# Half-gathered last chunks, a products tile of its own, and a last step that leaves VectorE, in a three-layer graph network

## The chip, the cores and the metric

The kernel runs on one core of a Trainium2 chip. The metric is the device time of one execution in microseconds. The figure quoted for the kernel before is the median of three runs. One further execution was profiled; its rows are quoted further down. Five engines of the core appear in the rows: PE (TensorE matmuls; PEld is its weight load), DVE (VectorE), ACT (ScalarE), POOL (GpSimd) and SP (SyncE). A name with a q behind it (DVEq, SPq) is the engine's sequencer, which reads the instruction stream, does register work, branches and waits, and hands instructions to the engine.

## What is computed

Two graph networks run one after the other on 6250 nodes with 256 features and 100000 edges: two pre-norm attention layers with 8 heads and a feed-forward part, then one layer with 4 heads whose keys get a vector added that depends on the edge's type. Cut to what matters:

```python
# layers 0 and 1 (8 heads of 32)
xn = layernorm(h) * g + b
q, k, v = xn @ wq + bq, xn @ wk + bk, xn @ wv + bv
scores = (q[dst] * k[src]).sum(per head) * scale       # per edge and head
attn = segment_softmax(scores, dst)
h = h + segment_sum(attn * v[src], dst) @ wo + bo
h = h + gelu(layernorm(h) @ w1 + b1) @ w2 + b2
# layer 2, "typed" (4 heads of 64)
mod_k = K[src] + 0.2 * rel_w[edge_type]
w = segment_softmax((Q[dst] * mod_k).sum(per head) / 8, dst)
x = segment_sum(w * V[src], dst) @ Wo + bo + node_features
out = x_in + (x - mean(x)) / sqrt(var(x) + eps) * gamma + beta
```

## The kernel before

A preparation (0 to 547 us of the profile) sorts the nodes by degree and computes keys, values and queries of layer 0. Then the three layers run one after the other, each a loop over 49 blocks of 128 nodes. A node of a block sits on its own partition, and its edges are taken slot by slot: slot s of the block holds the s-th edge of each of the 128 nodes. Keys and values of a slot (128 rows of 512 floats) are fetched by one indirect DMA that POOL issues. Four slots make a chunk (`CH`), six chunks a round (`CPS`); a block has as many chunks as its fullest node needs, and only the two fullest blocks need a second round. `kv` holds two rounds. `block_row` holds two words per block: the chunks of its last round and the number of earlier rounds. Each engine reads both at every block (`Blocks.next`, lines 395 to 405). The nine lightest blocks run first, then the others from the fullest down. In order: one block of 2 chunks, eight of 3, one of 8, one of 7, five of 6, fifteen of 5, eighteen of 4; 218 chunks, or 872 gathers, per layer.

What each engine does for a block b, in the order of its queue:

- POOL: `gather_nodes` (layers 0 and 1), `scatter` of an older block's result, then `gather_round` (1246): per chunk it waits until PE has used up the buffer (`used`) and until VectorE has passed the landing of the same chunk one round ago (`taken`), and issues four gathers.
- VectorE: waits for chunk 0, reads the block's words, `start` (1426), then `scores` (1298): per chunk the landing, the product with the query, in place in `kv` (`products`, 1313 to 1317), and for the chunk before it the sums per head (`head_sums`, 1319 to 1326). In the typed layer `add_relation` (1307) comes ahead of the product, in place too. `head_sums(c)` waits for product c by the semaphore `mul`. Then `maxima` (1364 to 1378), `second` for block b-2 (1478), residual and moments of block b-1 (1452 to 1465), the sum of the weights (1382), `scales` of block b-1 (467 to 471, waits for ACT's square root), `even_out` (1406) and `weigh` (1417), which multiplies the values of each chunk by the weights.
- In the typed layer `second` is the last step: four VectorE instructions (1483 to 1489) that multiply the normed row by `gamma`, add `beta` and the input row, and leave it in `rec_out` for the scatter.
- PE: projections and, in layers 0 and 1, the feed-forward part of older blocks; in the typed layer `relation_rows` for the next round; then `sums` (1839): four matmuls of a slot's values with the identity per chunk, in a loop over the chunks, each chunk once it is weighed.
- ACT: exponentials (`exp_round`, 1652), the square root (`deviation`, 463, which loads another table first), the copies between PE's steps. In the typed layer its order is `typed_iteration` (1755).
- SP: loads of slot indices, records and weights (1126 on).

The VectorE instructions of a chunk follow each other without a wait on the one just ahead:

```python
def next_chunk(c):
    if c: landed(c)
    if typed:
        if c: products(c - 1)
        add_relation(c)
    else: products(c)
    if c: head_sums(c - 1)
```

Of the kernel before, what the change touches and what calls it, by code (L numbers as in the profile page):

```python
# [8 lines left out]
I32 = mybir.dt.int32  # L9
BF16 = mybir.dt.bfloat16  # L10
# [19 lines left out]
KMAX = NB + E // W  # L30
TYPES = 64
# [41 lines left out]
class Passed:  # L73
# [7 lines left out]
    def wait(self):  # L81
        self.eng.reg_add(self.count, self.count, self.by)
        self.eng.wait_ge(self.semaphore, self.eng.snap(self.count, min_val=1))
# [19 lines left out]
def build(nc, x, src, dst, edge_type_64, w, out):  # L103

    with ExitStack() as ctx:
# [17 lines left out]
        block_table = dram("block_table", [NB, 2], I32)  # L123
# [3 lines left out]
        node_rows = node_table.rearrange("(b p) c -> b p c", p=P)[:, :, 0:1]  # L127
        rec_by_node = dram("rec_by_node", [NPAD, 4 * D])
        rec_dram = {l: dram(f"rec_dram{l}", [NB, P, 4 * D]) for l in (1, 2)}
        bias_dram = dram("bias_dram", [3, 15, D], BF16)  # L130
# [22 lines left out]
        block_row = sb("block_row", [1, NB * 2], I32)  # L153
# [7 lines left out]
        w_qkv = [sb(f"w_qkv{l}", [P, KD, 3 * D]) for l in range(3)]  # L161
# [9 lines left out]
        B_IN, B_QKV, B_O, B_2, B_ALL = 0, D, 10 * D, 13 * D, 15 * D  # L171
# [5 lines left out]
        gamma = sb("gamma", [P, D])  # L177
        beta = sb("beta", [P, D])
# [14 lines left out]
        prod = sb("prod", [P, D])  # L193
        acc = sb("acc", [P, D])
# [25 lines left out]
        ps_t = pb("ps_t", [P, 512])[:, 0:D].rearrange("p (c n) -> p c n", c=KD)  # L220
# [48 lines left out]
        bt_out = carve(2, I32)  # L269
# [72 lines left out]
        def whole_rows(vector):  # L342
            return vector.rearrange("(a n) -> a n", a=1).broadcast_to([P, D])

# [8 lines left out]
        bias_loads.append(bias_load(B_O + 2 * D, w["L1_gnn_bo"]))  # L353

# [3 lines left out]
        for c, k in enumerate("kvq"):  # L358
# [6 lines left out]
        ]  # L365
        later_loads = [
            (gamma[:], whole_rows(w["L1_gnn_gamma"])),
            (beta[:], whole_rows(w["L1_gnn_beta"])),
# [11 lines left out]
        for c, k in enumerate("kvq"):  # L380
            later_loads.append((w_qkv[2][:, :, c * D:(c + 1) * D], of_rows(w[f"L1_gnn_W{k}"])))
        later_loads.append((w_o[2][:], of_rows(w["L1_gnn_Wo"])))


        class Blocks:
# [9 lines left out]
            def next(self, b):  # L395

                def word(c, lo, hi):
                    sl = slice(2 * b + c, 2 * b + c + 1) if isinstance(b, int) else bass.ds(2 * b + c, 1)
                    return self.eng.value_load(block_row[0:1, sl], min_val=lo, max_val=hi)  # L399
                last, earlier = word(0, 1, CPS), word(1, 0, KMAX)  # L400
# [6 lines left out]
        class Later:  # L407
# [7 lines left out]
            def next(self, b):  # L415
                at = 2 * b + 1
                sl = slice(at, at + 1) if isinstance(b, int) else bass.ds(at, 1)
                earlier = self.eng.value_load(block_row[0:1, sl], min_val=0, max_val=KMAX - NB)
# [80 lines left out]
        with nc.Block() as block:  # L499
# [151 lines left out]
            def _(dve):  # L651
# [124 lines left out]
                def block_sizes():  # L776
# [300 lines left out]
        for l in range(3):  # L1077
# [46 lines left out]
            with nc.Block() as block:  # L1124
                @block.sync
                def _(sp):
                    if not typed:
                        sp.dma_start(w_1, of_rows(w["L0_gnn_w1"][l])).then_inc(s["wload"], 16)
                        sp.dma_start(w_2, of_rows(w["L0_gnn_w2"][l])).then_inc(s["wload"], 16)
                    looked_up, scored = Passed(sp, s["to_exp"]), Passed(sp, s["scaled"])  # L1130
# [76 lines left out]
                def _(pool):  # L1207
# [38 lines left out]
                    def gather_round(u, k, chunks_left):  # L1246
                        def gather(c):
# [4 lines left out]
                            for slot in range(c * CH, (c + 1) * CH):  # L1252
                                pool.indirect_dma_start(  # L1253
                                    kv[:, u * W + slot, :], None, kv_dram[l],
# [755 lines left out]
```

## Time and profile before

| | us |
|---|---|
| median of 3 runs (lowest to highest) | 4607.15 (4606.88 to 4612.92) |
| the profiled execution, device time | 4605.05 |
| its span, first to last instruction | 4603.3 |
| layer 0, layer 1, layer 2 (from the clearing of the semaphores between the layers) | 1320, 1328, 1408 |

The profiled execution lies 2 us under the median, and 1.75 us lie around its span. Every stage is a loop over blocks, so what counts is an engine's time per block against the block's period. Blocks of one size follow each other, so a stretch of the profile that holds only blocks of one size gives the period, and the idle time before an engine's instructions shows what it waited for there. An engine is the limit of a stretch if it has no gap in it other than those that each of its own instructions needs.

### The profile page before, as it was taken

What the parts mean: (1) busy time and instruction counts of PE and PEld (TensorE: products, weight loads), DVE (VectorE), ACT (ScalarE), POOL (GpSimd) and SP (SyncE); (2) the same over time, 40 slices, a digit from 0 to 9 for tenths busy, and PEclk for the clock granted to TensorE, in tenths of its full rate; (3) what the DMA queues carried; (4) which work ended last, traced back from release to release, by engine and by line L of the source; (5) the groups of instructions that cost most, each with busy time, mean ns of one, the idle gap of its engine ahead of it and who ended that gap; (6) DMA issues with size and microseconds to landing.
All of it is one profiled execution on the core that took longest, in us unless ns stands there. A gap on an engine that the chain in (4) does not pass through costs nothing. (4 is left out here: it accounts for less than half of the span.)

```text
span 4603.3 us, 97104 instructions
## 1 busy us (share of the span) xinstructions
PE 3569.8 (78%) x17128; PEld 2650.4 (58%) x17129; DVE 3561.1 (77%) x5459; ACT 1888.6 (41%) x4208; POOL 2960.7 (64%) x2969
## 2 busy tenths in 40 slices
PE   8876488788889999497888889997765666667675
PEld 6533166566667777365666667775554555455554
DVE  6733177788888887477888888884888999999897
ACT  3443144334444554253344445554443333333433
POOL 0044167777777775466777777773667777777774
PEclk9888689889999999798899999998777677777777
DMA  3363577777778886577777788883666766676663
GB/s 116 153 186 106 124 216 215 223 234 239 237 237 243 243 244 175 181 224 213 243 241 241 242 244 250 252 249 122 184 175 180 206 203 202 200 205 190 196 188 114
DMA packets 384184, 935.89 MB, mean 203 GB/s; under 512 B 143507, under 2 KB 156265, under 8 KB 384118
## 3 DMA queue, kind: packets, MB, share of 16 engines
q0 software_dynamic: 232080, 751.31, 55.7%
q1 hardware_dynamic: 151720, 183.05, 12.1%
q10 hardware_dynamic: 318, 0.84, 0.0%
q14 instruction: 48, 0.39, 0.0%
q8 instruction: 18, 0.29, 0.0%
HBM read 791.89 MB, written 143.30 MB: 203 GB/s over the span
## 5 line engine op out<-in xcount | busy, mean ns | idle before, releaser
L1253 POOL DMA_INDIRECT kv<-kv_dram,idx x2616 | 2584.5, 988 | 929.7 <-issue 735.0
L1848 PE MATMUL ps_acc<-kv,ident 128*128 x5232 | 1336.8, 420 | 61.7 <-DVE kv L1422 49.8
L1848 PEld LDWEIGHTS ps_acc<-kv,ident 128*128 128x128 f32 x5232 | 1104.4, 214 | 318.2 <-issue 143.2
L1317 DVE TENSOR_TENSOR kv<-kv,ps_q 128x1024 f32 x654 | 785.1, 1213 | 166.2 <-DMA kv<-kv_dram,idx 131.0
L1322 DVE TENSOR_REDUCE sc<-kv 128x32 f32 (+2 forms) x654 | 783.8, 1210 | 14.8 <-DVE kv L1317 13.1
L1422 DVE TENSOR_TENSOR kv<-kv,ps_q x654 | 753.2, 1214 | 2.8 <-DVE sm L1546 2.8
L1641 ACT COPY agg<-ps_acc 128x256 f32<-128x256 f32 x147 | 54.7, 372 | 1222.7 <-PE ps_acc L1851 838.6
L1842 PE MATMUL ps_acc<-acc_scaled,ident 128*128 128x256 f32 x306 | 139.9, 551 | 361.6 <-DVE acc_scaled L1386 361.6
L1899 PE MATMUL ps_big<-xnaT,w_ffn 128*128 128x128 f32 x3136 | 374.4, 278 | 2.8 <-ACT xnaT L1706 2.8
L1899 PEld LDWEIGHTS ps_big<-xnaT,w_ffn 128*128 128x128 f32 x3136 | 358.2, 192 | 14.7 <-issue 3.5
L1912 PE MATMUL ps_w<-w_ffn,shared 128*128 128x256 f32 x1568 | 364.6, 386 | 0.1
L488 PE MATMUL ps_kv<-w_qkv,xnbT 128*128 128x512 f32 x588 | 326.2, 682 | 0.0
L1912 PEld LDWEIGHTS ps_w<-w_ffn,shared 128*128 128x128 f32 x1568 | 289.8, 190 | 47.3 <-ACT shared L1713 0.3
L1309 DVE TENSOR_TENSOR kv<-kv,w_ffn x218 | 265.6, 1218 | 29.5 <-issue 29.5
L1842 PEld LDWEIGHTS ps_acc<-acc_scaled,ident 128*128 128x128 f32 x306 | 64.3, 261 | 378.4 <-DVE acc_scaled L1386 378.2
L1650 ACT ACT_TABLE_LOAD x94 | 120.6, 1283 | 340.5 <-DVE sm L1377 339.5
L476 PE MATMUL ps_t<-ident,xna 128*128 128x128 f32 x294 | 71.3, 329 | 225.8 <-ACT xna L1718 181.3
L1713 ACT ACTIVATE shared<-ps_big,b 128x128 f32<-128x128 f32 x784 | 217.6, 375 | 5.8 <-PE ps_big L1899 3.9
L631 POOL DMA_INDIRECT node_table<-kv x49 | 47.6, 971 | 250.8 <-DVE kv L751 236.2
L1217 POOL DMA_INDIRECT kv_dram<-rec_out,scatter_to x98 | 100.3, 1024 | 159.7 <-issue 157.2
L476 PEld LDWEIGHTS ps_t<-ident,xna 128*128 128x128 f32 x294 | 35.6, 156 | 276.1 <-ACT xna L1718 223.5
L488 PEld LDWEIGHTS ps_kv<-w_qkv,xnbT 128*128 128x128 f32 x588 | 109.7, 207 | 119.4 <-issue 119.4
(223 smaller groups left out, 4853.2 us busy)
## 6 DMA issues: line engine op xcount, KB each, us to landing
rec_dram<-rec_out SPq DMA_DIRECT2D x98, 512.0 KB, 4.3
rec_in<-rec_dram SPq DMA_DIRECT2D x98, 512.0 KB, 5.3
kv<-kv_dram,idx POOLq DMA_INDIRECT x2616, 3.8
rec_by_node<-rec_in SPq DMA_DIRECT2D x49, 512.0 KB
windows<-kv SPq DMA_DIRECT2D x49, 384.0 KB, 2.4
kv_dram<-rec_in SPq DMA_DIRECT2D x49, 256.0 KB
rec_out<-in_x SPq DMA_DIRECT2D x48, 128.0 KB
w_ffn<-in_L_gnn_w SPq DMA_DIRECT2D x4, 1024.0 KB, 6.4
```

What stands on the lines that cost most here:

```text
L488: mm = nc.tensor.matmul(to, ofT[:, c, :], wt[:, c, a:z], start=False, stop=(c == KD - 1))
L1253: pool.indirect_dma_start(kv[:, u * W + slot, :], None, kv_dram[l], bass.IndirectOffsetOnAxis(ap=idx[:, u, slot:slot + 1], axis=0)).then_i ...
L1309: nc.vector.tensor_tensor(at, at, rel_of(k, c).unsqueeze(2).broadcast_to([P, CH, H, DH]), ALU.add).then_inc(s["relk"], 1)
L1317: nc.vector.tensor_tensor(at, at, q, ALU.mult).then_inc(s["mul"], 1)
L1322: nc.vector.tensor_reduce(scw[:, slice(c * CH * H, (c + 1) * CH * H) if isinstance(c, int) else bass.ds(c * (CH * H), CH * H)].rearrange(" ...
L1422: nc.vector.tensor_tensor(at, at, wt.unsqueeze(3).broadcast_to([P, CH, H, DH]), ALU.mult).then_inc(s["weighted"], 1)
L1650: nc.scalar.copy(ps_query, flat(rec_in[:, one(b % RING), AT_Q:AT_Q + D])).then_inc(s["query"], 1)
L1713: nc.scalar.activation(gT[:, f, :], ps_big[:, f // 4, (f % 4) * P:(f % 4 + 1) * P], ACT.Gelu, bias=b_1[:, l, f:f + 1]).then_inc(s["g"], 1)
L1842: nc.tensor.matmul(ps_acc[:, 0:D], ident[:], acc_scaled[:], start=True, stop=False, skip_group_check=True)
L1848: mm = nc.tensor.matmul(ps_acc[:, 0:D], ident[:], at[:, :, slot, :].rearrange("p a d -> p (a d)"), start=False, stop=False, skip_group_che ...
L1899: mm = nc.tensor.matmul(to, w_1[:, c, f * P:(f + 1) * P], xnaT[:, c, :], start=(c == 0), stop=(c == KD - 1))
L1912: mm = nc.tensor.matmul(to, gT[:, f, :], w_2[:, f, :], start=False, stop=(f == KF - 1))
```

## The change

A third word per block, the number of half chunks (two slots) of the last round, is computed in the preparation (seven more small VectorE instructions in `block_sizes`) and read by POOL, VectorE and PE at every block. POOL gathers only the first half of a block's last chunk where the second half has no edge (not for chunk 0 of a round). VectorE waits for as many landed rows, by registers; PE sums only the slots that were gathered. VectorE still works four slots wide, over stale slots too, and so no longer in place: products (and, typed, key plus relation) go to a tile `work` of two chunks. A chunk's product may overwrite its place in `work` only when the sums per head of the chunk two before are done, hence a new wait. The typed last step becomes: PE transposes the normed row, ACT scales it by `gamma` on the way out of PSUM, PE adds `beta` (as a bias row), the row itself and the input row in PSUM, ACT copies the result to `rec_out`. To make room, layer 2's projection weights share layer 0's tile and are loaded at the start of layer 0.

```diff
-        block_table = dram("block_table", [NB, 2], I32)
+        block_table = dram("block_table", [NB, WORDS], I32)      # WORDS = 3
...
+        w_qkv = [sb(f"w_qkv{l}", [P, KD, 3 * D]) for l in range(2)]
+        w_qkv.append(w_qkv[0])
+        work = sb("work", [P, 2, CH * D])
...
+        def block_word(eng, b, c, lo, hi):
+            at = WORDS * b + c
+            sl = slice(at, at + 1) if isinstance(b, int) else bass.ds(at, 1)
+            return eng.value_load(block_row[0:1, sl], min_val=lo, max_val=hi)
+        def halves_of(eng, b):
+            return block_word(eng, b, 2, 1, 2 * CPS)
...  (block_sizes)
+                    ceil_div(b0[:, 5:6], b0[:, 0:1], CH // 2)
+                    step(nc.vector.tensor_scalar(b0[:, 6:7], b0[:, 3:4], -1.0, -float(2 * CPS), ALU.add, ALU.mult))
+                    step(nc.vector.tensor_tensor(b0[:, 5:6], b0[:, 5:6], b0[:, 6:7], ALU.add))
+                    nc.vector.tensor_copy(bt_out[0:NB, 2:3], b0[:, 5:6])
...  (SP, start of layer 0)
+                        for to, of in next_qkv:
+                            sp.dma_start(to, of).then_inc(s["wload"], 16)
...  (POOL, gather)
-                            for slot in range(c * CH, (c + 1) * CH):
+                            if c == 0:
+                                rows(c, range(CH))
+                                return
+                            rows(c, range(c * CH, c * CH + CH // 2))
+                            with pool.If(halves_left > 2 * c + 1):
+                                rows(c, range(c * CH + CH // 2, (c + 1) * CH))
+                                pool.nop()
...  (VectorE)
+                            dve.reg_alu(rows_due, halves, 2 * c, ALU.subtract)
+                            dve.reg_alu(rows_due, rows_due, 2, ALU.min)
+                            dve.reg_alu(rows_in, rows_due, 1, ALU.max)
+                            dve.reg_mul(landed_by, rows_in, LANDED // 2)
+                            landings[c].wait(landed_by)
...
-                            nc.vector.tensor_tensor(at, at, q, ALU.mult).then_inc(s["mul"], 1)
+                            nc.vector.tensor_tensor(worked(c), worked(c) if typed else chunk_of(k, c, 0), q,
+                                                    ALU.mult).then_inc(s["mul"], 1)
...  (next_chunk)
-                                landed(c)
+                                landed(c, halves)
+                            if c >= 2:
+                                dve.wait_ge(s["score"], chunk0 + c - 1)
+                                settle(dve)
...  (second; called only if not typed now)
-                            nc.vector.tensor_copy(scatter_to[:, one(b % OUT_RING)], flat(node_rank[:, one(b), 0:1]))
-                            step(nc.vector.tensor_tensor(xna[:], xna[:], gamma[:], ALU.mult))
-                            nc.vector.tensor_tensor(xnb[:], beta[:], x_in, ALU.add).then_inc(s["outx"], 1)
-                            nc.vector.tensor_tensor(flat(to[:, :, 0:D]), xna[:], xnb[:], ALU.add).then_inc(s["recq"], 1)
...
-                            scores(b, k, chunk0, filled, beside)
+                            scores(b, k, chunk0, filled, halves_of(dve, b), beside)
...  (ACT; turn_out(b - 1) ahead of start(b + 1), finish(b - 2) behind it)
+                    def turn_out(b):
+                        act.wait_ge(s["xT1"], b + 1)
+                        for c in range(KD):
+                            ins = nc.scalar.activation(xnaT[:, c, :], ps_t[:, c, :], ACT.Copy, scale=gamma[:, c:c + 1])
+                    def finish(b):
+                        nc.scalar.copy(scatter_to[:, one(b % OUT_RING)], flat(node_rank[:, one(b), 0:1]))
+                        act.wait_ge(s["outx"], b + 1)
+                        nc.scalar.copy(flat(rec_out[:, one(b % OUT_RING), 0:D]), ps_out).then_inc(s["recq"], 1)
...  (PE)
+                            with pe.If(filled > 1):
+                                whole_chunks(filled - 1)
+                            pe.wait_ge(s["weighted"], chunk0 + filled)
+                            add(filled - 1, range(CH // 2 - 1))
+                            with pe.If(halves > filled * 2 - 1):
+                                add(filled - 1, range(CH // 2 - 1, CH)).then_inc(s["used"], 1)
+                            with pe.Else():
+                                add(filled - 1, range(CH // 2 - 1, CH // 2)).then_inc(s["used"], 1)
...
+                    def out_sums(b):
+                        pe.wait_ge(s["xTs1"], b + 1)
+                        bias(ps_out, B_OUT)
+                        for c in range(KD):
+                            nc.tensor.matmul(ps_out[:, c * P:(c + 1) * P], xnaT[:, c, :], ident[:], ...)
+                        nc.tensor.matmul(ps_out, ident[:], flat(rec_in[:, one(b % RING), AT_X:AT_X + D]), ...)
...  (iteration; turn_hidden(b - 1) now in the typed layer too)
+                        if exists(b - 2) and typed:
+                            out_sums(b - 2)
-                            sums(k, chunk0, filled)
+                            sums(k, chunk0, filled, halves_of(pe, b))
```

## Rows read from the trace of the kernel before

**Rows 1.** First line of the page.

```profile
span 4603.3 us, 97104 instructions
```

**Rows 2.** Busy times by layer: stretch, us, then per engine busy us (instructions), clock.

```profile
547.50:1867.30 1319.80, 1125.35 (x5327) 852.81 (x5327) 1022.95 (x1511) 567.10 (x1281) 926.61 (x970) 0.92 0.76 225
1867.30:3195.70 1328.40, 1123.57 (x5327) 851.96 (x5327) 1042.95 (x1560) 578.91 (x1330) 928.63 (x970) 0.92 0.75 228
3195.70:4603.30 1407.60, 915.00 (x4739) 711.37 (x4739) 1229.49 (x1727) 535.25 (x1056) 995.13 (x921) 0.72 0.63 187
```

**Rows 3.** Same view, stretches of equal blocks: PE, PEld, DVE, ACT, POOL, clock.

```profile
833.76:999.40 165.64, 130.95 (x578) 98.78 (x578) 129.73 (x175) 57.47 (x130) 125.42 (x133) 0.84 0.79 236
1025.50:1414.10 388.60, 339.61 (x1581) 259.23 (x1580) 315.93 (x448) 161.50 (x364) 294.75 (x309) 0.93 0.80 238
1437.90:1802.50 364.60, 339.45 (x1677) 257.45 (x1676) 306.73 (x464) 182.82 (x416) 276.52 (x290) 0.99 0.82 243
3540.70:3679.60 138.90, 84.56 (x427) 66.77 (x426) 127.82 (x166) 42.71 (x84) 108.43 (x101) 0.71 0.68 201
3738.10:4120.10 382.00, 249.32 (x1294) 195.50 (x1293) 356.81 (x483) 138.86 (x273) 298.85 (x274) 0.74 0.69 202
4145.00:4552.80 407.80, 284.75 (x1457) 220.33 (x1457) 367.24 (x530) 170.89 (x336) 292.57 (x273) 0.74 0.64 191
```

**Rows 4.** Groups by line, POOL, 1025.5 to 1414.1: busy, mean ns, idle before.

```profile
L1253 POOL DMA_INDIRECT kv<-kv_dram,idx x281 | 266.4, 948 | 85.6 <-issue 79.5 <-DMA node_at<-node_table 2.1 <-PE ps_acc L1848 2.1
```

**Rows 5.** Groups by line, DVE, the same stretch (14 blocks).

```profile
L1317 DVE TENSOR_TENSOR kv<-kv,ps_q 128x1024 f32 x70 | 83.9, 1215 | 38.5 <-DMA kv<-kv_dram,idx 33.7 <-issue 4.9
```

**Rows 6.** Groups by line, DVE, 833.8 to 999.4 (5 blocks).

```profile
L1317 DVE TENSOR_TENSOR kv<-kv,ps_q 128x1024 f32 x30 | 36.0, 1215 | 24.1 <-DMA kv<-kv_dram,idx 22.2 <-issue 1.9
```

**Rows 7.** Groups by line, DVE, 1437.9 to 1802.5 (16 blocks).

```profile
L1436 DVE TENSOR_TENSOR prod<-rec_in,ps_q 128x256 f32<-128x256 f32 x16 | 6.7, 420 | 12.9 <-issue 12.9
```

**Rows 8.** Groups by line, DVE, 602.4 to 743.8 (7 blocks of 3 chunks).

```profile
L1494 DVE TENSOR_TENSOR rec_out<-h,ps_w 128x256 f32 (+1 forms) x7 | 2.9, 421 | 9.0 <-PE ps_w L1912 9.0
```

**Rows 9.** Timeline, DVE, layer 0: start us, us, instruction, idle before it.

```profile
1553.07 2.35 DVE L1317 TENSOR_TENSOR kv<-kv,ps_q 128x1024 f32 x2 [0.35 <-issue]
1555.34 1.21 DVE L1322 TENSOR_REDUCE sc<-kv 128x32 f32 x1
1556.47 1.21 DVE L1317 TENSOR_TENSOR kv<-kv,ps_q 128x1024 f32 x1
```

**Rows 10.** Timeline, DVE, layer 2, one block of four chunks.

```profile
4298.78 1.23 DVE L1309 TENSOR_TENSOR kv<-kv,w_ffn  x1 [0.83 <-issue]
...
4311.69 1.22 DVE L1322 TENSOR_REDUCE sc<-kv  x1 [0.24 <-DVE kv L1317]
...
4313.77 0.26 DVE L1377 TENSOR_TENSOR sm<-sm,mrun 128x100 f32<-128x100 f32 x1
4313.97 0.15 DVE L1483 COPY scatter_to<-node_rank  x1
...
4315.70 0.41 DVE L1454 TENSOR_TENSOR h<-rec_in,ps_t_w 128x256 f32<-128x256 f32 x1
...
4317.51 0.16 DVE L469 RECIPROCAL rs<-sd 128x1 f32<-128x1 f32 x1
```

**Rows 11.** Groups by line, ACT, 4145.0 to 4552.8 (16 blocks).

```profile
L465 ACT ACT_TABLE_LOAD x16 | 20.5, 1283 | 0.3
...
L465 ACT ACTIVATE sd<-mv,eps_col 128x1 f32<-128x1 f32 x16 | 4.7, 295 | 13.8 <-DVE mv L1465 13.8
```

**Rows 12.** Chain of waits, layer 2: VectorE's sequencer reading a block's two words.

```profile
4321.25 0.06 DVEq L399
...
4322.02 0.06 DVEq L399
```

**Rows 13.** SP's issue of a weight load at a layer's start (ns).

```profile
L1128 SPq DMA_DIRECT2D w_ffn<-in_L_gnn_w x1: 386/386/386, 547.5 to 547.5; - x1
```

**Rows 14.** Groups by line, DVE, 3540.7 to 3679.6 (4 blocks, layer 2).

```profile
L1317 DVE TENSOR_TENSOR kv<-kv,ps_q 128x1024 f32 x24 | 29.1, 1213 | 4.3 <-DMA kv<-kv_dram,idx 4.2
```

More of the change, by code:

```diff
@@ L30 @@
 KMAX = NB + E // W
+WORDS = 3
 TYPES = 64
@@ L79, in __init__, with wait @@
         eng.reg_mov(self.count, 0)
-    def wait(self):
-        self.eng.reg_add(self.count, self.count, self.by)
+    def wait(self, by=None):
+        self.eng.reg_add(self.count, self.count, self.by if by is None else by)
         self.eng.wait_ge(self.semaphore, self.eng.snap(self.count, min_val=1))
@@ L395, in next @@
             def next(self, b):
[L397 to L400, printed above, removed]
+                last, earlier = block_word(self.eng, b, 0, 1, CPS), block_word(self.eng, b, 1, 0, KMAX)
                 before = [self.eng.snap(reg, min_val=0, max_val=most)
@@ L1244, in gather_nodes, with gather_round, rows @@
                         pick(pool, b % RING, do, range(RING))
-                    def gather_round(u, k, chunks_left):
+                    def gather_round(u, k, halves_left):
+                        def rows(c, slots):
+                            for slot in slots:
+                                pool.indirect_dma_start(
+                                    kv[:, u * W + slot, :], None, kv_dram[l],
+                                    bass.IndirectOffsetOnAxis(ap=idx[:, u, slot:slot + 1], axis=0)).then_inc(
+                                        kv_sem[c], 16)
                         def gather(c):
@@ L1292, in chunk_of, with landed, worked, scores @@
                         return chunks[:, one((k % 2) * CPS + c), :, z * D:(z + 1) * D].rearrange("p a s d -> p (a s) d")
-                    def landed(c):
-                        landings[c].wait()
+                    def landed(c, halves=None):
+                        if halves is None:
+                            landings[c].wait()
+                        else:
+                            dve.reg_alu(rows_due, halves, 2 * c, ALU.subtract)
[3 more added lines that the diff above has]
+                            landings[c].wait(landed_by)
                         dve.sem_inc(s["taken"], 1)
-                    def scores(b, k, chunk0, filled, meanwhile=lambda: None):
+                    def worked(c):
+                        return work[:, one(c % 2), :].rearrange("p a (s d) -> p (a s) d", d=D)
+                    def scores(b, k, chunk0, filled, halves, meanwhile=lambda: None):
                         q = ps_query.unsqueeze(1).broadcast_to([P, CH, D])
@@ L1472, in row_free @@
                                 settle(dve)
-                                if not typed:
-                                    stored.wait()
-                                    settle(dve)
+                                stored.wait()
+                                settle(dve)
                                 dve.nop()
@@ L1532, in second_part @@
                         def second_part():
-                            if exists(b - 2):
+                            if exists(b - 2) and not typed:
                                 second(b - 2)
@@ L1569, in iteration @@
                         else:
-                            if exists(b - 2):
+                            if exists(b - 2) and not typed:
                                 settle(dve)
@@ L1838, in _, with sums @@
                 def _(pe):
-                    def sums(k, chunk0, filled):
+                    def sums(k, chunk0, filled, halves=None):
                         pe.wait_ge(s["scaled"], k + 1)
@@ L1958, in iteration @@
                             next_q(b - 3)
-                        if exists(b - 1) and not typed:
+                        if exists(b - 1):
                             turn_hidden(b - 1)
```

108 lines of the change are left out of this document (63 added, 45 removed).

## The prediction

> **What bounds the kernel now.** The span is 4603.3 us [rows 1], the profiled execution 4605.05 us, the median 4607.15 us: the sum below is made against the profiled execution, and 2 us are added at the end. First read the busy times by layer: layers 0 and 1 take 1320 and 1328 us, with PE at 85%, VectorE at 78% and POOL at 70%; layer 2 takes 1408 us with VectorE at 87% [rows 2]. No engine is full, so next read stretches of equal blocks [rows 3]. In layer 0 a period is 165.64/5 = 33.1 us with six chunks, 388.6/14 = 27.76 us with five and 364.6/16 = 22.79 us with four; in layer 2 it is 34.7, 29.38 and 25.49 us (138.9/4, 382/13, 407.8/16).
>
> In layer 0, POOL bounds. A gather is 0.948 us busy and has 85.6/281 = 0.30 us before it [rows 4]: 1.253 us each, and since 79.5 of the 85.6 us are its own issue, nothing else holds it up. A five-chunk block has 20 gathers, a scatter and a node gather: 22 x 1.253 = 27.6 us, the period. VectorE shows the other side: it waits 33.7/14 = 2.41 us per block for landings [rows 5], 22.2/5 = 4.44 us with six chunks [rows 6], and with four chunks 12.9/16 = 0.81 us ahead of its first instruction [rows 7], where the landing of chunk 0 is waited for. So VectorE's floors (the period without that wait) are 28.7, 25.35 and 21.98 us, POOL's 32.6, 27.6 and 22.6 us. With three chunks POOL isn't the limit: VectorE waits 9.0/7 = 1.3 us for PE's feed-forward [rows 8].
>
> In layer 2, VectorE bounds: no landing wait except with six chunks (4.2/4 = 1.05 us [rows 14]).
>
> **Part 1: fewer gathers.** Counting the edges per node of the reference's seeded inputs, 24 of the 49 blocks end in a half chunk: two of three chunks, the seven-chunk block (whose last chunk is chunk 0 of a round, so POOL gathers it whole), four of the five with six, nine of the fifteen with five, eight of the eighteen with four. That takes away 46 gathers per layer, 2 x 1.253 = 2.5 us of POOL in such a block. POOL's floors there become 30.1, 25.1 and 20.1 us. VectorE's work stays: it still does four slots. So the most that layers 0 and 1 can get is POOL down to VectorE's floor: 3.0 us in a six-chunk block, 2.4 in a five, 0.8 in a four. POOL's own additions (a word, a branch per chunk) hide behind the 0.948 us of a gather, as its waits and branches between chunks do now; without that cover, some 0.3 us per chunk.
>
> **Part 2: the wait on the sums.** `head_sums(c-2)` is VectorE's instruction just ahead of chunk c's first one. Now the two overlap: starts lie 1.13 us apart at 1.21 us each [rows 9]. With the wait, the second starts only when the first has finished and its semaphore has come round. The nearest row is the last product and its sums, which wait in just this way: 0.24 us idle [rows 10]. So 0.24 + 0.08 of lost overlap = 0.32 us, which I take as 0.33; bounds 0 (if the wait were free) and 0.46 (more register work behind it). It comes once for each chunk from the third of a round on: 117 per layer. Behind the wait stand the rest of the block's VectorE instructions, and everyone who waits for `to_exp`, `weighted` and `taken`.
>
> A rule speaks against this price. The Trainium skill, VectorE: DVE Perf Modes, section "The DRAIN you can't avoid", reports that eight copies take as long with a semaphore after each as with one after the last: the semaphore costs nothing extra. By that rule the 0.33 would be 0, which is rival 1 below. The trace disagrees: 1.13 us from start to start without a wait, 0.24 us of idle time with one.
>
> **Part 3: the third word.** VectorE's sequencer needs 0.77 us from one word to the next [rows 12]. The new read stands between `start` and the first product. In layers 0 and 1 the sequencer has just waited for `start`'s first instruction, and already the engine idles 0.35 us before the first product [rows 9]; in a four-chunk block of layer 2 it idles 0.83 us before `add_relation` [rows 10]. So the sequencer is late there, and the read adds in full: 0.75 us per block, bounds 0.45 and 1.0. Longer weighing covers it with six chunks in layer 2, where I take 0.36. The four register operations per landing run while VectorE computes; only for chunk 1 is that close: 0.1 us per block, bounds 0 and 0.35. The same read on PE stands ahead of `sums`: with three chunks, where PE decides, I take the same 0.75 us; elsewhere PE's slack covers it.
>
> **Part 4: the typed last step.** On VectorE, 4315.70 - 4313.97 = 1.73 us per block disappear. But the chain behind it doesn't move by as much: the reciprocal (line 469) waits for ACT's square root, which stands behind the exponential and a 1.28 us table load, and there ACT waits only 13.8/16 = 0.86 us for VectorE's moments [rows 11]. When the moments come 1.73 us sooner, the table load is late: the gain is 0.86 us per block, and VectorE then idles 0.87 us at line 469. The work moves to PE (two transposes, a bias row, three matmuls) and ACT (four instructions, about 2 us), both far from full in layer 2 [rows 2]; what hides it on ACT is its wait for PE's sums. At the end of the program it adds hops: 2 us.
>
> **The sum.** VectorE's new floors in layer 0, with (chunks - 2) x 0.33 + 0.75 + 0.1: 30.9, 27.2 and 23.5 us.
> Six chunks, half: 33.1 to 30.9, -2.2 x 4 = -8.5 (one of the five averaged periods is a little long). Five, half: 27.76 to 27.2, -0.57 x 9 = -5.1; five, whole: POOL's 27.6 still hides VectorE's 27.2, 0. Four: 22.79 to 23.5, half or not, since VectorE is now past POOL: +0.70 x 17 = +11.9. Three: +0.75 x 7 = +5.2. The two blocks of two rounds: 2 x 2.1 = +4.2. First and last blocks: +2. Together +10 per layer; layer 1's rows are alike, so +19 for both.
> Layer 2: four chunks, -0.86 + 0.66 + 0.75 + 0.1 = +0.65 x 18 = +11.7. Five, +0.98 x 15 = +14.7. Six: +0.92, less the landing wait of 1.05 us in the four half blocks: +0.4 in all. Three, +0.32 x 7 = +2.2. Two rounds, +2.6. End, +2. Together +34.
> Outside: three more loads ahead of layer 0's first slots on SP's queue, 0.39 us each [rows 13], and seven small steps in the preparation: +3 with bounds 0 and 6. The shared weight tile costs nothing else: the loads are done long before layer 2.
> 4605 + 19 + 34 + 3 = 4661; 2 more for the median: 4663, of which I make 4662 us, 1.2% slower. Without the costs of parts 2 and 3 the same floors would give -78 and -40 us, so this is a difference of about 115 us gained and 170 us spent. By the lower bounds of parts 2 and 3 (0.23, 0.45, 0) the sum is about 4590, by the upper ones (0.46, 1.0, 0.35) about 4760, both taken at once and so unlikely.
>
> **The rivals.**
> 1. *The wait on the sums is free, since VectorE runs in order.* Then VectorE's floors are 29.6, 26.2 and 22.8 us: -17 us per layer in 0 and 1, -3 in layer 2: 4572 us, 0.8% faster. The place is the start of each chunk from the third on, the price 0.33 us; each 0.1 us less is worth about 28 us, so it turns to faster below 0.13 us. For it: the landing wait falls in the same place, where VectorE waits anyway. Against: the 0.24 us row.
> 2. *The third word is hidden by a sequencer that runs ahead.* About the same size: -21 us per layer, +4 in layer 2: 4572 us. Against: the engine already waits for its sequencer in both rows.
> 3. *Everything counts:* POOL's gathers in full, 2 x 46 x 1.253 = 115 us, and 1.73 x 47 = 81 us of layer 2: 4411 us. It needs VectorE's floors to be wrong.
> 4. *The moved step makes another engine late.* PE's additions come ahead of `relation_rows`, ACT's ahead of its copies of the next block; if the exponential of layer 2 then comes 1 us late per block, +49: about 4710 us.
> 5. *The halves aren't left out* (the count is wrong, all blocks count as whole): the -8.5 and -5.1 are lost twice: 4690 us.
>
> **How the numbers follow.** Forecast 0.60 (its own range 4590 to 4740), rival 1 0.10, rival 2 0.07, rival 3 0.03, rival 4 0.15, rival 5 0.05. The predicted time is the forecast's, 4662. The range 4565 to 4725 takes in rivals 1, 2, 4 and 5 and leaves out rival 3 and the upper end of the forecast and of rival 4. A measurement of this kernel can tell about 0.2%, 9 us. Faster by more: rivals 1 to 3 and the forecast's low end, 0.23; within: 0.07; slower: 0.70.
>
> **What would show it.** The gathers drop from 2616 to 2478. VectorE's first product or relation of a chunk shows some 0.25 us of idle time behind the sums; the product behind `start` shows 1.1 us instead of 0.35; four-chunk periods grow to 23.5 us in layer 0 and 26.1 in layer 2; POOL shows gaps that wait for `taken`; line 469 shows 0.87 us of waiting for the square root. It is wrong if the first two rows don't grow, or if VectorE's landing wait stays as it is in half blocks.

## The result and the profile after

The changed kernel takes 4662.09 us (median of four, 4658.06 to 4667.14) against 4607.67 us for the kernel before: a ratio of 1.0111, with an interval of 1.0098 to 1.0123. It is 1.1% slower, as forecast, and the forecast of 4662 us stands on the measured time. That hit is partly luck: one term of the sum was 20 us too small, and several others together as much too large. The experiments below separate them.

The profiled execution took 4667.14 us, its span is 4665.4 us, 62 us more than that of the kernel before [rows 1]; the medians differ by 54 us, and the sum was +56 us. First the busy times of the three layers (stretch, us, then PE, PEld, DVE, ACT and POOL busy us with instructions; the clock is the first number behind them), to be laid beside [rows 2]:

```profile
567.60:1884.80 1317.20, 1132.64 (x5231) 851.59 (x5231) 1030.98 (x1511) 566.88 (x1279) 877.49 (x916) 0.92 0.71 213
1884.80:3226.40 1341.60, 1136.96 (x5231) 854.62 (x5231) 1050.97 (x1560) 579.52 (x1330) 887.83 (x924) 0.90 0.70 217
3226.40:4665.40 1439.00, 944.48 (x5084) 715.83 (x5084) 1182.87 (x1531) 579.20 (x1252) 866.03 (x875) 0.75 0.59 174
```

POOL has lost 49, 41 and 129 us, VectorE 47 us in layer 2, and yet each layer is longer. (The first stretch starts at the first block here, 20 us later than that of [rows 2].) So look at the idle time of VectorE. In the sixteen four-chunk blocks of layer 0 ahead of the last two (388.0/16 = 24.25 us each, against 22.79 [rows 3]), groups by line:

```profile
L1352 DVE TENSOR_TENSOR work<-kv,ps_q 128x1024 f32<-128x1024 f32 x64 | 76.7, 1220 | 26.0 <-issue 17.7 <-DVE sc L1358 8.3
...
L1474 DVE TENSOR_TENSOR prod<-rec_in,ps_q 128x256 f32<-128x256 f32 x16 | 6.7, 421 | 14.5 <-issue 14.5
...
L1522 DVE TENSOR_TENSOR rec_out<-h,ps_w 128x256 f32 x16 | 6.6, 414 | 0.2 <-PE ps_w L1995 0.2
```

The row of the kernel before that answers to the first, in the same sixteen blocks (the stretch of [rows 7]):

```profile
L1317 DVE TENSOR_TENSOR kv<-kv,ps_q 128x1024 f32 x64 | 76.3, 1214 | 6.4 <-issue 5.6 <-DMA kv<-kv_dram,idx 0.9
```

Ahead of the products 26.0 us are idle and not 6.4. 8.3 us of it wait for `sc`, the sums per head: 32 chunks (the third and fourth of each block) at 0.26 us. 17.7 us are "issue" and not 5.6, 0.76 us more per block: the sequencer's third word. One block on VectorE's timeline shows both in their places:

```profile
1479.73 0.42 DVE L1474 TENSOR_TENSOR prod<-rec_in,ps_q 128x256 f32<-128x256 f32 x1 [0.96 <-issue]
1480.19 0.42 DVE L1475 TENSOR_REDUCE sm<-prod 128x8 f32<-128x256 f32 x1
1481.71 2.35 DVE L1352 TENSOR_TENSOR work<-kv,ps_q 128x1024 f32<-128x1024 f32 x2 [1.10 <-issue]
1483.98 1.21 DVE L1358 TENSOR_REDUCE sc<-work 128x32 f32<-128x1024 f32 x1
1485.45 1.22 DVE L1352 TENSOR_TENSOR work<-kv,ps_q 128x1024 f32<-128x1024 f32 x1 [0.26 <-DVE sc L1358]
1486.59 1.21 DVE L1358 TENSOR_REDUCE sc<-work 128x32 f32<-128x1024 f32 x1
1488.06 1.22 DVE L1352 TENSOR_TENSOR work<-kv,ps_q 128x1024 f32<-128x1024 f32 x1 [0.26 <-DVE sc L1358]
```

In [rows 9] the first product came 0.35 us after `start` and the next chunk's product 1.13 us after the sums had begun. Now these are 1.10 and 1.47 us. Layer 2's four-chunk blocks (417.2/16 = 26.08 us against 25.49), same view:

```profile
L1344 DVE TENSOR_TENSOR work<-kv,w_ffn 128x1024 f32 x64 | 79.4, 1240 | 24.9 <-issue 24.9
L1352 DVE TENSOR_TENSOR work<-work,ps_q 128x1024 f32<-128x1024 f32 x64 | 77.9, 1218 | 7.6 <-DVE sc L1358 7.0
...
L474 DVE RECIPROCAL rs<-sd 128x1 f32<-128x1 f32 x16 | 2.6, 164 | 15.0 <-ACT sd L470 15.0
```

`add_relation` waits 24.9/16 = 1.56 us per block for the sequencer, where [rows 10] had 0.83; and the reciprocal, with no idle time before it in the kernel before, now waits 0.94 us for the square root. POOL meanwhile has time to spare. In six half blocks of five chunks in layer 0 (1241.4 to 1406.1 us) a new releaser stands behind its gathers, PE's release of a buffer (`used`; the prediction had named VectorE's, `taken`):

```profile
L1261 POOL DMA_INDIRECT kv<-kv_dram,idx x107 | 102.0, 953 | 43.5 <-issue 28.7 <-PE ps_acc L1898 14.3 <-DVEq L1328 0.6
```

By blocks (start to start, before and after, us; a half block is one whose last chunk is gathered in half):

| | layer 0 | layer 1 | layer 2 |
|---|---|---|---|
| 6 chunks, 4 half blocks | 32.93, 30.81 | 32.81, 30.84 | 34.74, 34.65 |
| 5 chunks, 9 half blocks | 27.77, 27.43 | 27.80, 27.37 | 29.39, 30.42 |
| 5 chunks, 6 whole blocks | 27.45, 27.39 | 27.52, 27.35 | 29.33, 30.33 |
| 4 chunks, 7 half blocks | 22.77, 24.06 | 22.81, 23.88 | 25.49, 26.09 |
| 4 chunks, 10 whole blocks | 22.90, 24.34 | 22.81, 24.09 | 25.43, 26.06 |
| 3 chunks, 6 whole blocks | 20.12, 21.13 | 20.73, 20.88 | 21.87, 21.89 |

### The profile page after: what moved, and what is told of

It reads as the page before. It is cut to its first block and busy times, and to the rows that moved or that the text cites. A ratio compares the mean times of both kernels' runs of the same rounds, so it can differ in the third digit from the quotient of the medians.

```text
span 4665.4 us, 100131 instructions
## 1 busy us (share of the span) xinstructions
PE 3621.1 (78%) x17281; PEld 2657.5 (57%) x17282; DVE 3531.8 (76%) x5270; ACT 1934.3 (41%) x4404; POOL 2750.3 (59%) x2831
## 3 DMA queue, kind: packets, MB, share of 16 engines
q1 hardware_dynamic: 151708, 182.79, 11.9%
## 5 line engine op out<-in xcount | busy, mean ns | idle before, releaser
L1261 POOL DMA_INDIRECT kv<-kv_dram,idx x2478 | 2388.1, 964 | 1140.8 <-issue 686.1
L1898 PE MATMUL ps_acc<-kv,ident 128*128 x4944 | 1285.8, 425 | 14.6 <-DVE kv L1460 10.3
L1898 PEld LDWEIGHTS ps_acc<-kv,ident 128*128 128x128 f32 x4944 | 1068.8, 219 | 246.9 <-issue 74.5
L1358 DVE TENSOR_REDUCE sc<-work 128x32 f32<-128x1024 f32 (+2 forms) x654 | 785.5, 1212 | 19.0 <-DVE work L1352 13.2
L1352 DVE TENSOR_TENSOR work<-kv,ps_q 128x1024 f32<-128x1024 f32 x436 | 523.7, 1220 | 183.7 <-issue 106.6
L481 PE MATMUL ps_t<-ident,xna 128*128 128x128 f32 x392 | 106.3, 363 | 536.5 <-ACT xna L1746 494.8
L481 PEld LDWEIGHTS ps_t<-ident,xna 128*128 128x128 f32 x392 | 50.2, 169 | 596.3 <-ACT xna L1746 546.7
L1344 DVE TENSOR_TENSOR work<-kv,w_ffn 128x1024 f32 x218 | 271.0, 1243 | 63.0 <-issue 63.0
L1892 PE MATMUL ps_acc<-acc_scaled,ident 128*128 128x256 f32 x306 | 166.0, 641 | 168.7 <-DVE acc_scaled L1424 128.8
L1352 DVE TENSOR_TENSOR work<-work,ps_q 128x1024 f32<-128x1024 f32 (+1 forms) x218 | 265.5, 1218 | 27.6 <-DVE sc L1358 25.6
L1892 PEld LDWEIGHTS ps_acc<-acc_scaled,ident 128*128 128x128 f32 x306 | 68.5, 279 | 221.6 <-DVE acc_scaled L1424 158.3
```

The lines of the kernel that those rows point to most:

```text
L481: mm = nc.tensor.transpose(to[:, c, :], of[:, c * P:(c + 1) * P], ident[:])
L1261: pool.indirect_dma_start(kv[:, u * W + slot, :], None, kv_dram[l], bass.IndirectOffsetOnAxis(ap=idx[:, u, slot:slot + 1], axis=0)).then_i ...
L1344: nc.vector.tensor_tensor(worked(c).rearrange("p s (h d) -> p s h d", h=H), chunk_of(k, c, 0).rearrange("p s (h d) -> p s h d", h=H), rel_ ...
L1352: nc.vector.tensor_tensor(worked(c), worked(c) if typed else chunk_of(k, c, 0), q, ALU.mult).then_inc(s["mul"], 1)
L1358: nc.vector.tensor_reduce(scw[:, slice(c * CH * H, (c + 1) * CH * H) if isinstance(c, int) else bass.ds(c * (CH * H), CH * H)].rearrange(" ...
L1892: nc.tensor.matmul(ps_acc[:, 0:D], ident[:], acc_scaled[:], start=True, stop=False, skip_group_check=True)
```

## The experiments

The first four runs stand beside 4609.33 us for the kernel before, the others beside 4609.60 us.

**1. A third slot for the products.** To see whether the wait on the sums costs what its idle row says, the chunk's first instruction waits for sums that are two instructions back.

```diff
-        work = sb("work", [P, 2, CH * D])
...
+            work_at = QKV if l else QKV - CH * D      # work's two slots and a free projection tile beside them
+            work = works[:, work_at:work_at + 3 * CH * D].rearrange("p (a n) -> p a n", a=3)
...
-                        return work[:, one(c % 2), :]...
+                        return work[:, one(c % 3), :]...
...
-                            if c >= 2:
-                                dve.wait_ge(s["score"], chunk0 + c - 1)
+                            if c >= 3:
+                                dve.wait_ge(s["score"], chunk0 + c - 2)
...  (SP)
-                    if l == 0:
+                    if l == 1:
                         for to, of in next_qkv:
```

> The changed kernel with a third slot in `work`, so that a chunk's first instruction waits for the sums of the chunk three before, which are two instructions back, and not for the instruction just ahead; the loads of layer 2's projection weights move from layer 0's start to layer 1's, because the third slot lies in their tile. Theory (the wait costs 0.33 us for each chunk from the third on): four-chunk blocks lose 0.66 us in all layers (layer 0 from 24.2 to 23.5, layer 2 from 26.1 to 25.4), five-chunk blocks of layer 2 0.99 us (30.4 to 29.4), half five-chunk blocks of layers 0 and 1 0.99 us (27.4 to 26.4), six-chunk half blocks 0.7 us, down to POOL's 30.1; whole five-chunk blocks of layers 0 and 1 nothing, since POOL's 27.6 holds them. 26 us in each of layers 0 and 1, 39 in layer 2: 4571 us against 4662. Rival (the wait is free, VectorE runs in order anyway): 4662 us, and the idle time moves to another row.

4577.23 us, 85 us less than the changed kernel; 4571 was expected. Layer 2's five-chunk blocks went from 30.33 and 30.42 to 29.27 and 29.45 us, its four-chunk blocks from 26.06 and 26.09 to 25.42 and 25.50: 0.30 to 0.35 us for each chunk from the third on. VectorE's timeline has the old spacing of 1.13 us from the sums to the next product back:

```profile
1515.38 1.21 DVE L1361 TENSOR_REDUCE sc<-works 128x32 f32<-128x1024 f32 x1
1516.50 1.21 DVE L1355 TENSOR_TENSOR works<-kv,ps_q 128x1024 f32<-128x1024 f32 x1
1517.63 1.21 DVE L1361 TENSOR_REDUCE sc<-works 128x32 f32<-128x1024 f32 x1
```

The wait is still there, but what it waits for has ended. So what costs is not a semaphore as such, but a wait for the instruction just ahead. Rival 1 falls.

**2. Two words instead of three.**

```diff
-                last, earlier = block_word(self.eng, b, 0, 1, CPS), block_word(self.eng, b, 1, 0, KMAX)
+                if self.halved:                                            # VectorE, POOL, PE
+                    self.halves = halves_of(self.eng, b)
+                    self.eng.reg_alu(self.last, self.halves, 1, ALU.add)
+                    self.eng.reg_alu(self.last, self.last, 1, ALU.logical_shift_right)
...
+                earlier = block_word(self.eng, b, 1, 0, KMAX)
...
-                            scores(b, k, chunk0, filled, halves_of(dve, b), beside)
+                            scores(b, k, chunk0, filled, blocks.halves, beside)
```

> The changed kernel, but VectorE, POOL and PE read two words per block and not three: the halves, from which they get the chunks by two register operations, and the earlier rounds. Theory (the third read is 0.75 us on VectorE's sequencer, wherever VectorE is the limit): four-chunk blocks lose 0.75 us in all layers, five-chunk blocks of layer 2 0.75, half five-chunk blocks of layers 0 and 1 0.75, half six-chunk blocks 0.7 down to POOL's 30.1, whole five-chunk blocks of layers 0 and 1 nothing; 25 us in each of layers 0 and 1 and 35 in layer 2, less 0.07 us per block for the register operations: 4580 us against 4662. The product behind `start` waits 0.35 us again and not 1.1. Rival (a sequencer that runs ahead hides the read): 4662 us.

4593.54 us, 68.5 us less; 82 were expected. In layer 0's four-chunk blocks (1396.0 to 1775.4 us) VectorE's groups by line show the gain and where a little of it went:

```profile
L1363 DVE TENSOR_TENSOR work<-kv,ps_q 128x1024 f32<-128x1024 f32 x64 | 76.7, 1220 | 13.5 <-DVE sc L1369 8.1 <-issue 5.4
...
L1485 DVE TENSOR_TENSOR prod<-rec_in,ps_q 128x256 f32<-128x256 f32 x17 | 7.2, 421 | 18.1 <-issue 18.1
```

The issue time ahead of the products fell from 17.7 to 5.4 us, 0.77 us per block, which is the price taken in part 3. But ahead of `start` it rose from 14.5/16 = 0.91 to 18.1/17 = 1.06 us: most likely because the two register operations behind the read also stand on the sequencer. Four-chunk periods fell by 0.45 to 0.63 us. Rival 2 falls.

**3. All chunks whole.**

```diff
-                    nc.vector.tensor_copy(bt_out[0:NB, 2:3], b0[:, 5:6])
+                    nc.vector.tensor_scalar(bt_out[0:NB, 2:3], b0[:, 4:5], 2.0, None, ALU.mult)
```

> The changed kernel with the third word set to twice the chunks, so that every last chunk is gathered, landed and summed whole: 2616 gathers again, everything else of the change stays. Theory (the gathers left out count only where POOL was the limit): half six-chunk blocks of layers 0 and 1 go from 30.8 back to 33.0 us, half five-chunk blocks from 27.4 to 27.7, all others stay: 4 x 2.1 + 9 x 0.3 = 11 us per layer, 2 to 4 in layer 2's six-chunk blocks: 4687 us against 4662. Rival (each gather left out counts, 1.25 us): 4662 + 115 = 4777 us. Rival (they are hidden everywhere): 4662 us.

4703.51 us: the gathers left out are worth 41 us in the changed kernel, where 25 were expected. (The two profiled executions differ by 35 us, since the profiled one of the changed kernel, 4667.14 us, was its slowest.) The half six-chunk blocks go back to 33.01 and 32.87 us, the half five-chunk blocks to 27.73 and 27.86, and landings stand ahead of products again (layer 0, nine such blocks, 1171.5 to 1421.0 us):

```profile
L1352 DVE TENSOR_TENSOR work<-kv,ps_q 128x1024 f32<-128x1024 f32 x45 | 54.2, 1220 | 22.5 <-issue 9.9 <-DMA kv<-kv_dram,idx 6.4 <-DVE sc L1358 6.2
```

These two groups make 11.5 us of layer 0's 17.1 and 12.5 of layer 1's 17.7. The rest is spread over the other blocks, and its cause stays open. Both rivals fall: 138 gathers at 1.25 us would be 172 us, 115 in layers 0 and 1 alone.

**4. The typed last step alone, on the kernel before.** The edit is the part of the diff from `B_OUT` and `ps_out` to `turn_out`, `finish` and `out_sums`; gathers, words and products are those of the kernel before.

```diff
-                            nc.vector.tensor_tensor(xna[:], xna[:], gamma[:], ALU.mult)      # and three more
+                            ins = nc.scalar.activation(xnaT[:, c, :], ps_t[:, c, :], ACT.Copy, scale=gamma[:, c:c + 1])
+                        nc.tensor.matmul(ps_out, ident[:], flat(rec_in[:, one(b % RING), AT_X:AT_X + D]), ...)
```

> The kernel before with one part of the change alone: the typed last step goes from VectorE to PE and ACT. Theory (1.73 us leave VectorE, but the square root is then held by its table load, so 0.86 us of it count): 47 x 0.86 = 40 us: 4567 us against 4607; VectorE waits some 0.9 us per block at the reciprocal, and a four-chunk period of layer 2 goes from 25.49 to 24.6 us. Rival (all of it counts): 47 x 1.73 = 81 us, 4526 us. Rival (PE or ACT becomes late): 4607 us or more, with VectorE waiting for the exponential of the typed layer.

4592.54 us, a ratio of 0.9967 (0.9955 to 0.998): 17 us and not 40. Layer 2's four-chunk blocks do what was expected, 25.43 to 24.59 and 25.49 to 24.64 us, so 0.84 us of the 1.73 count, with the reciprocal waiting for the square root. But the five-chunk blocks gain nothing: 29.28 us (whole) and 29.73 (half), against 29.33 and 29.39. In nine of them (3845.0 to 4112.6 us) VectorE's time went into a wait for landings:

```profile
L1315 DVE TENSOR_TENSOR kv<-kv,ps_q 128x1024 f32 x45 | 54.7, 1215 | 10.0 <-DMA kv<-kv_dram,idx 9.7
...
L467 DVE RECIPROCAL rs<-sd 128x1 f32<-128x1 f32 x9 | 1.5, 164 | 8.4 <-ACT sd L463 8.4
```

POOL is why, and the trace of the kernel before had it: all of its rows in nine five-chunk blocks of layer 2 (3855.6 to 4120.1 us, 264.5 us).

```profile
L1253 POOL DMA_INDIRECT kv<-kv_dram,idx x181 | 191.7, 1059 | 55.1 <-issue 50.6 <-PE ps_acc L1848 2.1 <-DVEq L1296 1.8
L1217 POOL DMA_INDIRECT out<-rec_out,scatter_to x9 | 16.2, 1800 | 2.7 <-issue 2.7
```

191.7 + 55.1 + 16.2 + 2.7 = 265.7 us (181 gathers, as one lies across the border of the stretch): POOL is as full there as VectorE, since a gather takes 1.059 us and not 0.948 [rows 4]. I had read POOL's price in layer 0 and carried it over. Run 8 asks why it differs.

**5. One word.** The table's third word holds 16 x the earlier rounds + the halves; in `Blocks.next` every engine reads that word alone and takes it apart.

```diff
+                both = block_word(self.eng, b, 2, 1, 16 * KMAX)
+                self.eng.reg_alu(self.r_earlier, both, 4, ALU.logical_shift_right)
+                self.eng.reg_alu(self.r_halves, both, 15, ALU.bitwise_and)
+                self.eng.reg_alu(self.r_last, self.r_halves, 1, ALU.add)
+                self.eng.reg_alu(self.r_last, self.r_last, 1, ALU.logical_shift_right)
...
```

> The changed kernel, but all engines read one word per block, which holds the halves and the earlier rounds, and get the three numbers by four register operations. Against the run with two words (4593.5 us) one more read is gone from each engine. Theory (the 0.8 to 0.9 us before `start`'s first product in four-chunk blocks of layers 0 and 1 is VectorE's sequencer, which reads words, and not the landing of chunk 0 as the prediction had it): that idle time falls to some 0.3 us and those periods by 0.6 more, from 23.6 to 23.0 us; half five-chunk blocks of layers 0 and 1 to 25.9, four-chunk blocks of layer 2 from 25.45 to 24.8, whole five-chunk blocks of layer 2 only to 29.3, where POOL holds them: 62 us less than with two words, 4531 us. Rival (those 0.8 us were waits for chunk 0): four-chunk blocks of layers 0 and 1 stay at 23.6, 4555 us.

4537.41 us; 4531 was expected, 4555 by the rival. Four-chunk blocks of layer 0 take 23.02 and 22.74 us, and the time ahead of `start`, in sixteen of them (1391.7 to 1757.8 us), falls from 0.91 to 0.34 us:

```profile
L1486 DVE TENSOR_TENSOR prod<-rec_in,ps_q 128x256 f32<-128x256 f32 x16 | 6.7, 419 | 5.4 <-issue 5.4
```

So that idle time was VectorE's own sequencer and not the landing of chunk 0. The trace of the kernel before says the same: in the block whose `start` begins at 1551.85 us, the sequencer is through its wait for chunk 0 at 1548.83 us, and then reads the two words.

**6. One word and the third slot.** Both edits together.

> The changed kernel with both: a third slot in `work` and one word per block. Theory (the wait on the sums and the reads are separate costs on the same engine, so they add, down to the next limit): four-chunk blocks of layers 0 and 1 22.5 us (POOL's 22.6 holds the whole ones), half five-chunk blocks 25.4, half six-chunk blocks 30.1, layer 2's four-chunk blocks 24.1, its half five-chunk blocks 28.2 and its whole ones 29.3 (POOL): 107 us less in layers 0 and 1 and 85 less in layer 2 than the changed kernel, 4470 us. Rival (they hide each other, as both are idle times of one sequencer): the larger one alone, 4531 us.

4472.81 us: a ratio to the kernel before of 0.9703 (0.9687 to 0.972), so 3.0% faster than it and 4.1% faster than the changed kernel. 4470 was expected. The 3.0% is not the worth of the change alone: this run also drops one of the two reads that the kernel before makes per block (between runs 2 and 5 that is 56 us), and the kernel before with one word was not run. The costs add until POOL holds: four-chunk blocks of layers 0 and 1 take 22.15 to 22.63 us, half five-chunk blocks 25.27 and 25.34, half six-chunk blocks 30.29 and 30.23, layer 2's four-chunk blocks 24.30 and 24.43. In nine half five-chunk blocks of layer 0 (1153.1 to 1380.5 us, 25.27 us each) POOL is nearly without waits, and VectorE has one large wait left, for ACT's square root:

```profile
L1367 DVE TENSOR_TENSOR works<-kv,ps_q 128x1024 f32<-128x1024 f32 x45 | 53.9, 1214 | 3.7 <-issue 3.1 <-DVE sc L1373 0.6
...
L476 DVE RECIPROCAL rs<-sd 128x2 f32<-128x2 f32 x9 | 1.5, 165 | 10.0 <-ACT sd L472 10.0
```

```profile
L1276 POOL DMA_INDIRECT kv<-kv_dram,idx x163 | 154.4, 947 | 49.7 <-issue 46.9 <-PE ps_acc L1913 1.5 <-DVEq L1343 0.9
```

25.27 us is the floor of 25.35 that the prediction had read for VectorE in five-chunk blocks. That floor is not VectorE's work alone: 10.0/9 = 1.1 us per block of it is the wait for the square root. It stands in the kernel before as well (in the sixteen blocks of [rows 7]), and neither the prediction nor a run here touches it in layers 0 and 1:

```profile
L459 DVE RECIPROCAL rs<-sd 128x2 f32<-128x2 f32 x16 | 2.6, 166 | 18.2 <-ACT sd L455 18.2
```

**7. The same, all whole.**

```diff
+                    step(nc.vector.tensor_scalar(b0[:, 5:6], b0[:, 4:5], 2.0, None, ALU.mult))      # beside run 6's edits
```

> As the run with one word and a third slot, but with every last chunk gathered and summed whole. Theory (what the gathers left out are worth is what POOL is past VectorE's floor, and that floor is now low): half six-chunk blocks of layers 0 and 1 33.0 and not 30.1, half five-chunk blocks 27.7 and not 25.4, half four-chunk blocks 22.7, half five-chunk blocks of layer 2 29.4 and not 28.2: 82 us more than with halves, 4552 us. Rival (halves are worth the 41 us that they are worth in the changed kernel): 4511 us.

4582.01 us: the same 138 gathers are now worth 109 us, not the 41 of run 3 and more than the 82 expected; the rival falls. The half five-chunk blocks of layers 0 and 1 go to 27.77 and 27.80 us (2.5 each), the half six-chunk ones to 32.97 and 33.02, the half five-chunk ones of layer 2 from 28.25 to 29.49. Not foreseen were 2.5 us in layer 2's half six-chunk blocks and 0.8 to 1.1 us in the half four-chunk blocks of layers 0 and 1. POOL is full in both: its rows add up to 142.2 us in the 141.0 us of those four blocks of layer 2 (3535.4 to 3676.4 us, 1.089 us per gather), and to 162.6 us in the 162.1 us of seven such blocks of layer 0 (1642.4 to 1804.5 us). VectorE in the nine half five-chunk blocks of layer 0 (1165.7 to 1415.7 us):

```profile
L1368 DVE TENSOR_TENSOR works<-kv,ps_q 128x1024 f32<-128x1024 f32 x45 | 54.0, 1216 | 25.7 <-DMA kv<-kv_dram,idx 22.6 <-issue 3.1
```

22.6/9 = 2.5 us of landings per block: this is what the halves remove, if VectorE has nothing else in its way.

**8. The query in SBUF, on the kernel before.**

```diff
+        query_sb = sb("query_sb", [P, D])
...
-        ps_query = ps_q[:, 0:D]
+        ps_query = query_sb[:]
```

> The kernel before with one edit: ACT copies a block's query to a tile in SBUF and not to PSUM, so that the products of layers 0 and 1 read both operands from SBUF, as `add_relation` does in layer 2. Theory (POOL's issue of a gather takes 1.75 to 1.8 us and not 0.95 while VectorE runs an instruction with two operands in SBUF, which is why a gather takes 1.06 us on the mean in layer 2's five-chunk blocks): the mean gather of layers 0 and 1 goes from 0.95 to about 1.06 us, the five-chunk period from 27.5 to some 29.7, the six-chunk one from 33.0 to 35.6, the four-chunk one from 22.8 to 24.4: 70 us per layer, 4750 us. Rival (the long gathers of layer 2 come from something else): 4607 us, and gathers of 0.95 us.

4836.41 us, a ratio of 1.0495 (1.0477 to 1.0512): the theory holds, and the effect is larger than expected (4750). Five-chunk blocks of layer 0 take 30.53 and 30.60 us. POOL there (1070 to 1410 us), and then three gathers beside VectorE's products in its timeline:

```profile
L1254 POOL DMA_INDIRECT kv<-kv_dram,idx x222 | 244.4, 1101 | 67.7 <-issue 64.3 <-PE ps_acc L1849 1.5 <-DVEq L1297 0.9
```

```profile
1107.07 0.96 POOL L1254 DMA_INDIRECT kv<-kv_dram,idx  x1 [0.31 <-issue]
1108.34 1.86 POOL L1254 DMA_INDIRECT kv<-kv_dram,idx  x1 [0.30 <-issue]
1110.51 0.95 POOL L1254 DMA_INDIRECT kv<-kv_dram,idx  x1 [0.30 <-issue]
```

```profile
1108.16 1.23 DVE L1318 TENSOR_TENSOR kv<-kv,query_sb 128x1024 f32 x1 [4.98 <-DMA kv<-kv_dram,idx]
1109.30 2.34 DVE L1323 TENSOR_REDUCE sc<-kv 128x32 f32 x2
```

The gather that starts inside the product ends at 1110.20 us, 0.81 us after the product's end at 1109.39. It is no single case: in layers 0 and 1 of this run 269 gathers start between 0.06 and 1.0 us after the beginning of such a product, and every one of them ends 0.81 to 0.84 us after the product does, whenever it began; they take 1.09 to 1.98 us by how much of the product was left. In layer 2 of the kernel before, the 141 gathers that start in that part of `add_relation` end 0.81 to 0.84 us after it. So a gather is held until the instruction is through. With the query in PSUM the same product leaves gathers at 0.948 us [rows 4]: of the 337 that start inside it in layers 0 and 1 of the kernel before, none takes more than 0.97.

## Why the prediction was right, and where it was not

**Part 1, right.** 2478 gathers; half six-chunk blocks at 30.8 us (30.9 predicted), half five-chunk blocks at 27.4 (27.2), whole ones unchanged behind POOL. The landing waits of [rows 5] and [rows 6] are gone there, and in the five-chunk ones POOL waits instead. Run 3 puts the part at 41 us.

**Part 2, right.** 0.26 us of idle time plus 0.08 of lost overlap, as taken; run 1 gives 0.30 to 0.35 us per chunk where VectorE is the limit, 85 us in all. The rule in the Trainium skill, VectorE: DVE Perf Modes, section "The DRAIN you can't avoid", that a semaphore behind each instruction costs nothing extra, does not hold here where the next instruction waits for that semaphore: starts are 1.47 us apart with the wait and 1.13 us without one or with one that has already passed.

**Part 3, right in its price, wrong in one floor.** The third read costs 0.77 us (0.75 taken). But the step that failed, and the term that was mis-sized by it, is the floor of four-chunk blocks in layers 0 and 1. The prediction took the 0.81 us ahead of `start` [rows 7] for a wait for the landing of chunk 0, so that VectorE would have that much to give before it passed POOL: 21.98 us. The row named no DMA, only "issue", and that was to be taken at its word: run 5 shows that it is the sequencer reading two words. The chain through VectorE was already the limit at 22.8 us, so the whole cost of 1.5 us came on top, less what PE's feed-forward wait gave back. The term was +0.70 x 17 = +11.9 per layer; it measures +23.3 in layer 0 and +20.4 in layer 1.

What made up for most of these 20 us: the terms for three-chunk blocks and for blocks of two rounds. They were +5.2 and +4.2 per layer in layers 0 and 1. Three-chunk blocks measure +5.0 in layer 0 but -0.2 in layer 1: the dearer products ate up VectorE's wait for PE's feed-forward [rows 8], which shrank by 0.75 us per whole block in layer 0 and by 1.43 in layer 1. Blocks of two rounds measure -0.8 and +2.0. Layer 2 came 3 us and the preparation 4 us under its term; the latter says little, since over all these runs the first block starts between 565.2 and 572.7 us. The profiled executions differ by 62 us where the sum had 56; the 6 us left lie in smaller terms, about half of them in the half five-chunk blocks of layers 0 and 1 (-3.1 and -3.9 us, -5.1 predicted).

**Part 4, right where VectorE alone was the limit.** 0.94 us of waiting for the square root (0.87 predicted), 0.84 us gained in four-chunk blocks (0.86). In five-chunk blocks of layer 2 the statement "VectorE bounds" was incomplete, as POOL is full there as well. The sum didn't suffer, since parts 2 and 3 lift VectorE to 30.4 us, above POOL's 29.4; run 4 did. Layer 2's terms came out at +15.3 (five chunks, +14.7 predicted) and +10.6 for the seventeen measured four-chunk blocks (+0.65 x 17 = +11.1).

**The rivals.** 1 and 2 fall by runs 1 and 2, and 5 by the count of gathers. Of rival 3 this much is true: with the costs of parts 2 and 3 taken away, and one read fewer than in the kernel before, the changed kernel is at 4472.81 us, not at the 4411 that all gathers and the whole typed step would give, since VectorE's floors and the square root remain. Rival 4 has no row: run 4 is faster, and VectorE's wait ahead of the sum of the weights, which needs the exponential, is 2.2 us in sixteen four-chunk blocks of layer 2 before and 2.3 after.

## What to carry to other kernels

A saving on one engine is worth what that engine is past the next one, and the same edit often spends that difference: here 138 gathers were worth 41 us beside a late VectorE and 109 us beside an early one. On an engine that bounds, count the sequencer too: here a word read per block cost 0.77 us and a wait for the instruction just ahead 0.3 us, more than many of VectorE's small instructions, and both went away, by packing words and by one more buffer. VectorE's idle time put down to "issue" was its own sequencer at work here, so it was no slack; and an issue price read in one stage has to be read again in the next. A floor read as "period less one wait" can hold another wait, as the 1.1 us for the square root here.

## What the runs showed of the hardware

That POOL's issue of a gather depends on what VectorE reads was not expected. A gather that starts well inside a VectorE instruction with both operands in SBUF ends 0.81 to 0.84 us after that instruction, and so takes up to 2.0 us and not 0.95; moving one operand of the products from PSUM to SBUF made the whole kernel 5% slower (run 8). The Trainium skill, SBUF — State Buffer, section "SBUF: two separate sides", says that VectorE and GpSimd (POOL) share a pair of ports under an exclusive lock, which an instruction of VectorE with two SBUF inputs holds against a GpSimd operation that reads SBUF. Run 8 agrees: the gather, whose indices lie in SBUF, is held for the rest of VectorE's instruction and ends 0.8 us behind it. That the ports are what holds it is the page's account; the runs show the hold. Had I weighed that rule in the prediction, layer 2's `add_relation` would have led me to POOL's row there.
